# Gate and up steps taken two query tiles at a time, 1024 elements wide

## What was changed

For the 512-wide slices two token tiles are taken as one step. The PSUM tiles `g_ps` and `u_ps`, `silu_sb`, `hmul` and the ladder's scratch tiles become 1024 wide; a step has 16 gate matmuls, then 16 up matmuls, one SiLU, one multiply, one ladder over 1024 elements and two transposes. The 256-wide slice still takes one tile per step. `v_mul`, for which TensorE waits before it writes a PSUM buffer again, is now the multiply that reads the buffer and no longer the memset behind the ladder. The widened buffers are cut here.

```diff
@@ -962,12 +962,12 @@
...
-            make_ladder(p6, 512)
+            make_ladder(p6, 1024)
...
@@ -975,55 +975,68 @@
...
+                    pi = [0]
                     for ii, (io, iw) in enumerate(isl_bounds):
                         wt("sync", mP, mP.v)
                         t_g = dma("sync", wg_sb[:, :, 0:iw], wgts_r[:, :, io:io + iw])
                         t_u = dma("sync", wu_sb[:, :, 0:iw], wuts_r[:, :, io:io + iw])
                         wtt("tensor", t_g)
                         wtt("tensor", t_u)
-                        for qt in range(TH // P):
-                            tb = qt % 2
+                        pair = iw == 512
+                        qsteps = [(qt, qt + 1) for qt in range(0, TH // P, 2)] \
+                            if pair else [(qt,) for qt in range(TH // P)]
+                        for qts in qsteps:
+                            tb = pi[0] % 2
+                            pi[0] += 1
+                            W2 = iw * len(qts)
                             if a_si[tb]:
                                 wt("tensor", mA, a_si[tb])
                             if v_mul[tb]:
                                 wt("tensor", mV, v_mul[tb])
-                            for kc in range(KC):
-                                em("tensor", lambda e, kc=kc, qt=qt, iw=iw, tb=tb, tbase=tbase: e.matmul(
-                                    g_ps[tb][:, 0:iw],
-                                    h2q[:, kc, tbase + P * qt:tbase + P * (qt + 1)],
-                                    wg_sb[:, kc, 0:iw],
-                                    start=(kc == 0), stop=(kc == KC - 1)))
+                            for j, qt in enumerate(qts):
+                                off = 512 * j
+                                for kc in range(KC):
+                                    em("tensor", lambda e, kc=kc, qt=qt, iw=iw, tb=tb, tbase=tbase, off=off: e.matmul(
+                                        g_ps[tb][:, off:off + iw],
+                                        h2q[:, kc, tbase + P * qt:tbase + P * (qt + 1)],
+                                        wg_sb[:, kc, 0:iw],
+                                        start=(kc == 0), stop=(kc == KC - 1)))
                             p_gu = 0
-                            for kc in range(KC):
-                                p_gu = em("tensor", lambda e, kc=kc, qt=qt, iw=iw, tb=tb, tbase=tbase: e.matmul(
-                                    u_ps[tb][:, 0:iw],
-                                    h2q[:, kc, tbase + P * qt:tbase + P * (qt + 1)],
-                                    wu_sb[:, kc, 0:iw],
-                                    start=(kc == 0), stop=(kc == KC - 1)),
-                                    mP if kc == KC - 1 else None)
+                            for j, qt in enumerate(qts):
+                                off = 512 * j
+                                last_j = j == len(qts) - 1
+                                for kc in range(KC):
+                                    p_gu = em("tensor", lambda e, kc=kc, qt=qt, iw=iw, tb=tb, tbase=tbase, off=off: e.matmul(
+                                        u_ps[tb][:, off:off + iw],
+                                        h2q[:, kc, tbase + P * qt:tbase + P * (qt + 1)],
+                                        wu_sb[:, kc, 0:iw],
+                                        start=(kc == 0), stop=(kc == KC - 1)),
+                                        mP if (kc == KC - 1 and last_j) else None)
+                            WS = 512 * (len(qts) - 1) + iw
                             wt("scalar", mP, p_gu)
-                            a_si[tb] = em("scalar", lambda e, iw=iw, tb=tb: e.activation(
-                                silu_sb[tb][:, 0:iw], g_ps[tb][:, 0:iw], AF.Silu), mA)
+                            a_si[tb] = em("scalar", lambda e, WS=WS, tb=tb: e.activation(
+                                silu_sb[tb][:, 0:WS], g_ps[tb][:, 0:WS], AF.Silu), mA)
                             wt("vector", mA, a_si[tb])
                             for tk in tdma[tb]:
                                 wtt("vector", tk)
-                            em("vector", lambda e, iw=iw, tb=tb: e.tensor_tensor(
-                                hmul[tb][:, 0:iw], silu_sb[tb][:, 0:iw], u_ps[tb][:, 0:iw],
+                            v_mul[tb] = em("vector", lambda e, WS=WS, tb=tb: e.tensor_tensor(
+                                hmul[tb][:, 0:WS], silu_sb[tb][:, 0:WS], u_ps[tb][:, 0:WS],
                                 ALU.mult), mV)
                             dr("vector")
-                            emit_quant(hmul[tb][:, 0:iw], hmul[tb][:, 0:iw], iw)
+                            emit_quant(hmul[tb][:, 0:W2], hmul[tb][:, 0:W2], W2)
                             v_hq = em("vector", lambda e: e.memset(
                                 smallf[0:1, 61:62], 0.0), mV)
-                            v_mul[tb] = v_hq
                             wt("sync", mV, v_hq)
                             tdma[tb] = [dmaT("sync",
                                              hq[:, io // P:io // P + iw // P, P * qt:P * (qt + 1)],
-                                             hmul[tb][:, 0:iw].rearrange("p (c q) -> p c q", q=P))]
+                                             hmul[tb][:, iw * j:iw * (j + 1)].rearrange(
+                                                 "p (c q) -> p c q", q=P))
+                                        for j, qt in enumerate(qts)]
                     wt("tensor", mA, mA.v)
```

More of the change, by code:

```diff
@@ L968, in build @@
             wu_sb = sb("wu_sb", [P, KC, 512], BF16, p6)
-            silu_sb = [sb(f"silu_sb{i}", [P, 512], BF16, p6) for i in range(2)]
-            hmul = [sb(f"hmul{i}", [P, 512], BF16, p6) for i in range(2)]
+            silu_sb = [sb(f"silu_sb{i}", [P, 1024], BF16, p6) for i in range(2)]
+            hmul = [sb(f"hmul{i}", [P, 1024], BF16, p6) for i in range(2)]
             wd_sb = [sb(f"wd{i}", [P, 512], BF16, p6) for i in range(4)]
@@ L977, in build @@
                 with contextlib.ExitStack() as pga:
-                    g_ps = [psum(f"g_ps{th}_{i}", P, 512, F32, pga) for i in range(2)]
-                    u_ps = [psum(f"u_ps{th}_{i}", P, 512, F32, pga) for i in range(2)]
+                    g_ps = [psum(f"g_ps{th}_{i}", P, 1024, F32, pga) for i in range(2)]
+                    u_ps = [psum(f"u_ps{th}_{i}", P, 1024, F32, pga) for i in range(2)]
                     a_si = [0, 0]
```

## The program it belongs to

```python
def fp4_quant_dequant(x):
    shape = x.shape
    xb = x.reshape(shape[:-1] + (shape[-1] // BLOCK, BLOCK))
    scale = jnp.max(jnp.abs(xb), axis=-1, keepdims=True) / 6.0
    scale = jnp.maximum(scale, jnp.float32(1e-12))
    xn = xb / scale
    idx = jnp.searchsorted(_MID, jnp.abs(xn))
    q = _GRID[idx] * jnp.sign(xn) * scale
    return q.reshape(shape)

def fp4_linear(x, w):
    return jnp.einsum('bsk,nk->bsn', fp4_quant_dequant(x), fp4_quant_dequant(w))

gate = fp4_linear(x, w_gate)      # 1024 -> 2816
y = fp4_linear(x, w_up)           # 1024 -> 2816
h = _silu(gate) * y
return fp4_linear(h, w_down)      # 2816 -> 1024
```

## The kernel as it stood

| | before |
|---|---|
| time, median of 3 runs | 4527.02 us (4504.92 to 4531.72) |
| the profiled execution's own time | 4494.13 us |
| its span, slowest core | 4492.6 us |
| TensorE busy | 2486.4 us (55%) |
| VectorE busy | 2999.4 us (67%) |
| ScalarE busy | 1201.5 us (27%) |
| VectorE's share of the chain that ended last | 51%, and 11% for its queue |
| TensorE's share of that chain | 21% |
| SiLU (L1010), 96 times | 53.9 us, mean 562 ns |
| mean granted TensorE clock, slowest core | 0.746 |

### One profiled run, no edit

How to read it: one execution, slowest core, us unless ns; L and a number is a source line. 1 busy time by engine, 2 the same in 40 slices (tenths; PEclk the granted TensorE clock), 3 DMA queues, 4 the chain that set the end, 5 groups by cost and what they waited for, 6 DMA issues and landing times.

```text
span 4492.6 us, 35476 instructions; the slowest of 8 cores (4466.3 to 4492.6 us)
## 1 busy us (share of the span) xinstructions
PE 2486.4 (55%) x9132; PEld 895.3 (20%) x9132; DVE 2999.4 (67%) x5096; ACT 1201.5 (27%) x1276; POOL 196.6 (4%) x316
## 2 busy tenths in 40 slices
PE   8656755988878787865555600004434364333437
PEld 8611211322222222211100200001111131111113
DVE  0166665208999999999812569977777734777771
ACT  0011101058989898966500000000000000000000
POOL 0001101000010001000000000000000000000000
PEclk9977777778999999987755755556666677666668
DMA  7410112312222222222220110011111012111102
GB/s 244 147 60 33 48 46 85 73 45 55 68 69 59 69 71 70 65 68 63 52 75 10 32 34 14 12 31 29 29 28 28 19 45 72 28 28 28 29 18 89
DMA packets 260949, 243.83 MB, mean 54 GB/s; under 512 B 193040, under 2 KB 229264, under 8 KB 255632
## 3 DMA queue, kind: packets, MB, share of 16 engines
q1 hardware_dynamic: 234512, 130.66, 11.2%
q0 software_dynamic: 26240, 110.92, 8.0%
HBM read 157.36 MB, written 46.66 MB: 45 GB/s over the span
## 4 chain that ended last, share of the span: by engine, by line
DVE 51%; PE 21%; DVEq 11%; DMA 7%; issue 6%; ACT 3%; SPq 1%; POOL 0%; ACTq 0%; POOLq 0%
PE mod_ps L259 4%; PE dp_ps L1047 4%; PE v_ps L581 3%; DVEq L193 3%; DVE lad_w L199 3%; PE bc L801 3%; PE qk_ps L463 3%; DVE x_own L199 3%; ACT pb L737 2%; DMA wu_sb<-wuts 2%; DVE lad_w L222 2%; DVE lad_ab L194 2%; DVE lad_g L219 2%; DVE lad_bm L182 2%; DVEq L201 2%
## 5 line engine op out<-in xcount | busy, mean ns | idle before, releaser
L737 ACT ACTIVATE pb<-s_ps,negc 128x1024 bf16<-128x1024 f32 x1024 | 1038.2, 1218 | 113.2 <-PE s_ps L709 112.5
L996 PE MATMUL g_ps<-wg_sb,h2q 128*128 128x512 bf16 (+1 forms) x768 | 296.1, 561 | 1186.2 <-DMA wu_sb<-wuts 733.2
L705 PE MATMUL s_ps<-qb,kb 64*128 64x512 bf16 x1024 | 398.7, 392 | 180.4 <-ACT pb L737 119.2
L720 PE MATMUL pv_ps<-pb,vres 128*65 128x512 bf16 x992 | 418.1, 421 | 86.6 <-DVE O L771 86.6
L709 PE MATMUL s_ps<-qb,kb 64*128 64x512 bf16 x1024 | 410.1, 403 | 0.0
L1010 ACT ACTIVATE silu_sb<-g_ps 128x512 bf16<-128x512 f32 (+1 forms) x96 | 53.9, 562 | 1303.9 <-PE u_ps L1003 1303.9
L726 PE MATMUL pv_ps<-pb,vres 128*65 128x512 bf16 x992 | 393.4, 397 | 0.0
L996 PEld LDWEIGHTS g_ps<-wg_sb,h2q 128*128 128x128 bf16 x768 | 96.5, 133 | 1357.8 <-issue 1342.0
L154 ACT ACT_TABLE_LOAD x5 | 6.4, 1283 | 964.7 <-DMA h2q<-h2qt 328.2
L463 PE MATMUL qk_ps<-h,wqk 128*128 128x512 bf16 x768 | 225.7, 448 | 30.5 <-DVE h L408 17.5
L705 PEld LDWEIGHTS s_ps<-qb,kb 64*128 64x128 bf16 x1024 | 93.9, 93 | 656.1 <-issue 656.1
(11 more groups left out here) (165 smaller groups left out, 3834.9 us busy)
## 6 DMA issues: line engine op xcount, KB each, us to landing
wmod<-wmod POOLq DMA_DIRECT2D x8, 3072.0 KB, 12.7
x_own<-x SPq DMA_DIRECT2D x2, 8192.0 KB, 42.7
x_own<-wgate POOLq DMA_DIRECT2D x22, 512.0 KB, 4.6
x_own<-wup POOLq DMA_DIRECT2D x22, 512.0 KB, 4.7
x_own<-wdown POOLq DMA_DIRECT2D x16, 704.0 KB, 6.2
wd<-wdts SPq DMA_DIRECT2D x88, 128.0 KB, 2.1
wg_sb<-wgts SPq DMA_DIRECT2D x10, 1024.0 KB, 5.2
wu_sb<-wuts SPq DMA_DIRECT2D x10, 1024.0 KB, 7.4
```

What stands on the lines that cost most here:

```text
L705: em("tensor", lambda e, kt=kt, qoff=qoff, pb=pb, sAB=sAB: e.matmul(sAB[:, 0:512], kbuf[pb][0:64, P * kt:P * (kt + 1)], qbuf[pb][0:64, qof ...
L720: em("tensor", lambda e, ktp=ktp, qs2p=qs2p, gp=gp, h0=h0: e.matmul(pv_ps[0][:, 512 * qs2p:512 * (qs2p + 1)], vres[:, ktp, 65 * h0:65 * (h ...
L737: exp_at[g] = em("scalar", lambda e, sAB=sAB, pAB=pAB: e.activation(pAB[:, 0:1024], sAB[:, 0:1024], AF.Exp, bias=negc[:], scale=1.0), mA)
L996: em("tensor", lambda e, kc=kc, qt=qt, iw=iw, tb=tb, tbase=tbase: e.matmul(g_ps[tb][:, 0:iw], h2q[:, kc, tbase + P * qt:tbase + P * (qt + 1)],
```

## On the chip

The edit saved 2.3% of the run time.

The changed kernel takes 4387.99 us (median of 10 runs, 4369.63 to 4423.18) against 4498.45 us for the kernel before (10 runs, 4475.76 to 4531.72): 110.5 us less. The ratio is 0.9766, with a 95% interval from 0.9738 to 0.9794, which at 4498.45 us is a gain of 93 to 118 us. It compares fast runs alone: the run of 4423.18 us, in which four cores had a granted TensorE clock of only 0.70 to 0.71, is not in it. The profiled execution took 4392.69 us. The kernel before was timed seven more times beside the changed one, which moved its median from 4527.02 to 4498.45 us.

The account below looks back on a forecast made before the run. The prediction took VectorE to bound the gate and up stage where the change acts. From 4527 us it subtracted 168 us for the pairs and added 65 us for slice boundaries: 4424 us, between 4380 and 4462 us.

Parts of the forecast that it names:

- the boundary term: At slice boundaries, VectorE waits longer for the first pair's matmuls, second transpose and wider SiLU: 6.5 us over ten slices, 65 us.
- the matmul part: At each slice boundary, the first pair's doubled matmuls at the mixed pace of the second eight: 5.2 us, or less.
- The rival that would have ended slower: Longer TensorE pauses keep its clock low at first pairs and in the down projection: 4612 us; 0.02 for slower.
- a saving: In the gate and up stage, the 1024-wide ladder removes about 4.2 us from each of 40 pairs, together 168 us.

## Afterwards

### Why the prediction was right

**The main cause.** The kernel became faster because VectorE, which sets the pace of the gate and up stage, runs its rounding ladder once for the 1024 elements of two token tiles instead of twice, for 512 each time. With everything else of the change kept and only the ladder split into two 512-wide halves, the ratio to the kernel before went from 0.9766 to 1.0098 (1.0060 to 1.0136); with only the ladder widened, and the matmuls, SiLU and multiplies as they were, it was 0.9749 (0.9709 to 0.9789). That last kernel also releases PSUM at the multiply, but the release is not the cause: put back behind the ladder in the changed kernel, it left the ratio at 0.9759. One part was enough, and without it there was no gain.

**What half the instructions are worth.** The prediction took 4.2 us for a pair (one step of two token tiles), from a ladder of width 1024 that the stage before already ran in 17.94 us; it measured 4.11 us (23.58 us to 19.47 us). The reading of the rate was right because the same program held the same ladder at both widths. The groups of lines of the changed kernel show what a wide instruction costs, those of the kernel with the split ladder what a narrow one does:

```profile
L199 DVE TENSOR_SCALAR lad_w<-lad_ab 128x1024 bf16<-128x1024 f32 x224 | 139.9, 687 | 4.7 <-issue 0.4
...
L225 DVE TENSOR_TENSOR hmul<-lad_w,lad_s 128x1024 bf16<-128x1024 bf16 x40 | 49.0, 1226 | 3.3 <-issue 0.4
```

```profile
L199 DVE TENSOR_SCALAR lad_w<-lad_ab 128x512 bf16<-128x512 f32 x320 | 114.8, 422 | 6.1
...
L225 DVE TENSOR_TENSOR hmul<-lad_w,lad_s 128x512 bf16<-128x512 bf16 x80 | 55.4, 692 | 6.7 <-issue 0.9
```

Two narrow instructions cost 2 x 422 - 687 = 157 ns more than a wide one on the first line and 2 x 692 - 1226 = 158 ns more on the last, though one processes its elements twice as fast as the other: a fixed cost of about 0.16 us an instruction, on top of a cost per element. The other lines of the ladder give 0.15 to 0.17 us by the same sum, except one (L191, 2 x 629 - 1161 = 97 ns). Summed over the 22 instructions of the ladder, the multiply and the memset, the mean durations fall from 2 x 11.22 to 18.81 us for a pair, which is 3.6 of the 4.11 us; the remaining 0.5 us are gaps between instructions (what is left of a step beside these durations), 2 x 0.57 us before and 0.66 us now.

The Trainium skill, "VectorE: DVE Perf Modes", section "The TRN2 errata — SBUF-src ops pay a fixed extra latency per instruction", gives (N+151)/0.96 ns for an fp32 tensor_tensor add of N elements; by it an estimate for this ladder is 691 ns at 512 elements and 1224 ns at 1024. The trace agrees: the ladder's fp32 multiply (L194) takes 692 ns at 512 and 1225 ns at 1024. The same section of the Trainium skill advises tiles of 512 elements or more so that the fixed part is spread. Here there was more to gain beyond 512: the step from 512 to 1024 took another 17% off the time of a pair (23.58 to 19.47 us).

**Where it was off: the boundary term.** At a slice boundary the weights of the next slice are loaded, and VectorE waits until the first step has filled PSUM. The prediction charged each of ten such boundaries 6.5 us: 5.2 us for the first step's additional 16 matmuls "at the mixed pace of the second eight", 1.18 us for a second transpose and 0.6 us for the wider SiLU, which is 7.0 us, taken down because the clock might rise sooner. The total came to 56 us instead of 65, and the matmul part to 3.45 us. The windows of one boundary of the changed kernel show why (window and its length in us; busy time and count of TensorE's matmuls, its weight loads, VectorE, ScalarE and GpSimd; then the granted TensorE clock as a share of full speed, DMA share and GB/s):

```profile
3111.00:3122.40 11.40, 0.00 (x0) 0.00 (x0) 0.00 (x0) 0.00 (x0) 0.00 (x0) 0.50 0.69 207
3122.44:3125.20 2.76, 2.76 (x7) 1.01 (x8) 0.00 (x0) 0.00 (x0) 0.00 (x0) 0.50 0.00 0
3125.20:3128.00 2.80, 2.80 (x11) 1.12 (x10) 0.00 (x0) 0.00 (x0) 0.00 (x0) 0.76 0.00 0
3128.08:3131.50 3.42, 3.42 (x17) 1.57 (x16) 0.00 (x0) 0.00 (x0) 0.00 (x0) 1.00 0.00 0
```

TensorE starts at its lower level (0.50, 1.2 GHz) after the wait for the weights, rises while the gate matmuls run, and is at its upper level (1.00, 2.4 GHz) for all 16 up matmuls: 3.47 us, 0.217 us each, at every one of the eight boundaries of this core. The extra matmuls were paid mostly at the upper level, where the prediction priced all of them at the mixed pace of one short burst. That burst was also slower than most: eight up matmuls took 2.62 us in the row it read, 2.2 us in the mean of the eight boundaries. The weight load took back part of what this saved: it became 0.51 us longer (7.40 to 7.91 us), which was not in the sum. With the first two tiles of each slice taken singly the boundary fell from 21.9 to 18.1 us (means of eight) and the total stayed at 0.9753 of the kernel before, because the 3.8 us won at a boundary are about what the pair that is no longer taken had saved (4.11 us).

**What did not count.** That the 256-wide slices and the earlier release of PSUM change little was right: from first multiply to last transpose the 256-wide slices took 64.2 and 64.6 us before, 64.7 and 64.0 us after, and with the release put back behind the ladder the ratio was 0.9759 (0.9700 to 0.9819). The rival that would have ended slower, a TensorE kept at its lower level in the down projection as well, did not come about: its 704 matmuls took 162.1 us after 160.5 us.

**The predicted time.** The prediction subtracted 103 us from 4527 us, 2.3%; the measured ratio is also 2.3% below 1, and the difference of the medians, 110.5 us, is 2.5%. That 4388 us were measured where 4424 us were forecast is mostly the start: the kernel before has a median of 4498 us over ten runs, 29 us under the three runs that the prediction started from. The other 7 us are errors that partly cancel: a boundary term 9 us too high and a saving 4 us too high (168 for 164 us), and 2.5 us that the sum of the trace does not account for. The measured time lies only 8 us above the low end of the range, 4380 us.

### What to carry to other kernels

Where one engine's chain of short elementwise instructions sets the pace, price a wider instruction from two widths of the same operation in the trace: twice the duration of the narrow one minus that of the one twice as wide is the fixed cost, and it is won once for each instruction that goes away. Widening also makes the first step behind every wait longer, because its producer has to fill the whole width before the engine can start; subtract that once for each such wait (here 56 of 164 us). If the producer is already hidden behind the slow engine, as TensorE was here, its own batching and an earlier buffer release bring nothing.

### What the runs showed of the hardware

Two things had not been expected. The up-weight load of 1024 KB took 7.91 us behind two transposes where it took 7.40 us behind one, means of eight boundaries; in the other four kernels, all with two transposes, it took 7.83 to 7.89 us. The load begins 3.2 us after the first transpose, and whether they share the transfer engines in that time was not tested, so the cause stays open. And on the slowest core the up matmuls of the first pair ran at 0.217 us each at every boundary, although TensorE had been waiting for weights before: with 16 gate matmuls ahead of them the clock had reached its upper level there, while with eight ahead the eight up matmuls took anything between 1.74 and 2.96 us. It is not so without exception: among the 80 first pairs of all eight cores in that execution there are three, on cores 4 and 5, whose 16 up matmuls took 4.21 us, at a mean granted clock of 0.81.
